# A two-layer edge network with attention: 16-bit lines, the counting mask in PSUM, messages ahead of pointer products, later bulk copies

## The edit

- The line of sources is loaded as rows, turned to unsigned 16-bit numbers on VectorE and stored to DRAM by the kernel; the line of cuts is stored as 16-bit floats. The readers of both lines take 16-bit elements.
- In the first stage TensorE multiplies a group's message ahead of its pointer products, and the scan of the group before stands ahead of the comparison `reached` on VectorE.
- The counting mask `before` is made on GpSimd ahead of the first stage, and one product with the identity puts it into PSUM bank 1, where the counting reads it; layer 2's transposes all go to bank 0.
- GpSimd's waits for the zeroed aggregates and the put indices stand ahead of its first put instead of its first fetch.
- The bulk copies of layer 2 begin at group 3; what is left over is issued beside those of groups 6 to 10.

```diff
...
@@ -66,7 +67,8 @@
     sum_table = nc.dram_tensor("sum_table", (ALL, DV), F32, kind="Internal").ap()
-    cut_line = nc.dram_tensor("cut_line", (EP,), F32, kind="Internal").ap()
+    cut_line = nc.dram_tensor("cut_line", (EP,), BF16, kind="Internal").ap()
+    src_line = nc.dram_tensor("src_line", (EP,), U16, kind="Internal").ap()
 
@@ -103,7 +105,7 @@
                     n *= k
-                words = n if dt != BF16 else (n + 1) // 2
+                words = n if dt not in (BF16, U16) else (n + 1) // 2
                 v = area[:, at[0]:at[0] + words]
@@ -126,11 +128,12 @@
         zeros = carve(8 * D)
-        cut = carve(2, GE)
-        src_row = carve(2, GE, dt=I32)
+        cut = carve(2, GE, dt=BF16)
+        src_row = carve(2, GE, dt=U16)
         top = carve(2, GE)
         featT = carve(2, GE)
-        first_free = 3 * D + 4 * TILES + 8 * D + 4 * 2 * GE
+        before = carve(GE)
+        first_free = 3 * D + 4 * TILES + 8 * D + 3 * 2 * GE + GE
         rest = arena[:, first_free:ARENA]
...
@@ -169,7 +172,7 @@
         sums = carve(2, TG, DV)
-        att_row = carve(GE, dt=I32)
+        att_row = carve(GE, dt=U16)
         scores = carve(TG, HEADS)
...
@@ -366,6 +371,7 @@
             sp.dma_start(cut_line.rearrange("(p t) -> p t", t=TILES), cut[:, 0, 0:TILES]).then_inc(cut_stored, 16)
+            sp.dma_start(src_line.rearrange("(p t) -> p t", t=TILES), src_row[:, 0, 0:TILES]).then_inc(cut_stored, 16)
             sp.wait_ge(cut_made, 2)
@@ -374,7 +380,7 @@
                          zeros[0:(NP - N) // 2, 0:2 * D].rearrange("p (r d) -> p r d", r=2)).then_inc(pads_zeroed, 16)
-            sp.wait_ge(cut_stored, 16)
+            sp.wait_ge(cut_stored, 32)
 
@@ -395,6 +401,12 @@
 
+            def bulk(g, n):
+
+                late = 3
+                pieces = [g - late] if g >= late else []
+                return pieces + [c for c in (G + g - 3 * late,) if G - late <= c < n]
+
             sp.wait_ge(a_stored, 16 * G)
@@ -409,9 +421,10 @@
                                  ).then_inc(c_cut_in[u], 16)
-                    rows = slice(g * BLOCK, min((g + 1) * BLOCK, N))
-                    sp.dma_start(node_table[rows, 2 * D:NODE], x[rows, :]).then_inc(x_copied, 16)
-                    for chunk in ((g,) if g > 1 else (g, G + g)):
+                    for chunk in bulk(g, G):
+                        rows = slice(chunk * BLOCK, min((chunk + 1) * BLOCK, N))
+                        sp.dma_start(node_table[rows, 2 * D:NODE], x[rows, :]).then_inc(x_copied, 16)
+                    for chunk in bulk(g, G + 2):
                         sp.dma_start(
@@ -486,6 +499,10 @@
                                     pattern=[[-1, P]], channel_multiplier=1).then_inc(consts_made, 1)
+            nc.gpsimd.memset(before[:], 1.0).then_inc(consts_made, 1)
+            pool.wait_ge(consts_made, 3)
+            nc.gpsimd.affine_select(out=before[:, GE - P:GE], in_=before[:, GE - P:GE], compare_op=ALU.is_gt, fill=0.0,
+                                    base=0, pattern=[[-1, P]], channel_multiplier=1).then_inc(consts_made, 1)
 
@@ -497,12 +514,6 @@
             pool.wait_ge(ptr_made, 1)
-            pool.wait_ge(puts_made, 1)
-            pool.wait_ge(agg_zeroed, 16 * G)
-            nc.gpsimd.memset(before[:], 1.0).then_inc(consts_made, 1)
-            pool.wait_ge(consts_made, 3)
-            nc.gpsimd.affine_select(out=before[:, GE - P:GE], in_=before[:, GE - P:GE], compare_op=ALU.is_gt, fill=0.0,
-                                    base=0, pattern=[[-1, P]], channel_multiplier=1).then_inc(consts_made, 1)
             for g in range(G + 2):
@@ -510,6 +521,9 @@
                 b = g - 2
+                if b == 0:
+                    pool.wait_ge(puts_made, 1)
+                    pool.wait_ge(agg_zeroed, 16 * G)
                 if b >= 0:
@@ -584,7 +598,7 @@
                     wait(act, c_root_done, g)
-                    nc.scalar.copy(featT[0:D, 1 - u, :], bank[1 - u][0:D, 0:GE]).then_inc(c_xT_made, 1)
+                    nc.scalar.copy(featT[0:D, 1 - u, :], bank[0][0:D, 0:GE]).then_inc(c_xT_made, 1)
                 if b >= 0:
@@ -689,14 +703,15 @@
 
-            dve.wait_ge(lines_loaded, 32)
+            dve.wait_ge(lines_loaded, 48)
             link(nc.vector.tensor_tensor(cut[:, 1, 0:TILES], setup[:, 0:TILES], setup_prev[:, 0:TILES], ALU.not_equal))
+            nc.vector.tensor_copy(src_row[:, 0, 0:TILES], src_i[:])
             nc.vector.tensor_scalar(cut[:, 0, 0:TILES], cut[:, 1, 0:TILES], NEG, None, ALU.mult).then_inc(cut_made, 1)
             dve.wait_ge(cut_made, 1)
             link(nc.vector.memset(top[0:D, 1, GE - 1:GE], 0.0))
             nc.vector.memset(chunk_hi[0:CH, :, P:CW], float(P)).then_inc(cut_made, 1)
 
-            dve.wait_ge(lines_loaded, 64)
+            dve.wait_ge(lines_loaded, 80)
             link(nc.vector.tensor_tensor(setup_f[0:CH, :], setup[0:CH, :], setup_prev[0:CH, :], ALU.subtract))
@@ -715,13 +730,6 @@
                 u, b = g % 2, g - 1
-                if g < G:
-                    wait(dve, *turn(a_row_in, g, 16))
-                    wait(dve, a_picked, g - 1)
-                    for h in range(2):
-                        made = nc.vector.tensor_scalar(reached[0:CH, u, h * GE:(h + 1) * GE], src_row[0:CH, u, :],
-                                                       chunk_at[0:CH, h:h + 1], None, ALU.is_ge)
-                    made.then_inc(a_reached, 1)
                 if b >= 0:
@@ -730,6 +738,14 @@
                                                  top[0:D, 1 - v, GE - 1:GE], ALU.add, ALU.max).then_inc(a_max_done, 1)
+                if g < G:
+                    wait(dve, *turn(a_row_in, g, 16))
+                    wait(dve, a_picked, g - 1)
+                    for h in range(2):
+                        made = nc.vector.tensor_scalar(reached[0:CH, u, h * GE:(h + 1) * GE], src_row[0:CH, u, :],
+                                                       chunk_at[0:CH, h:h + 1], None, ALU.is_ge)
+                    made.then_inc(a_reached, 1)
+                if b >= 0:
                     wait(dve, a_picked, b + 1)
@@ -763,9 +779,9 @@
             dve.wait_ge(ptr_made, 1)
-            dve.wait_ge(consts_made, 4)
             nc.vector.memset(featT[D:D + 1, :, :], 1.0).then_inc(c_ones_made, 1)
             link(nc.vector.memset(top[0:D, 1, GE - 1:GE], 0.0))
+            dve.wait_ge(c_mask_made, 1)
             for g in range(G):
@@ -776,7 +792,7 @@
                     counted = nc.vector.scalar_tensor_tensor(
-                        matched[:, j, lo:GE], src_row[:, u, 0:GE - lo], src_f[:, t:t + 1], before[:, lo:GE],
+                        matched[:, j, lo:GE], src_row[:, u, 0:GE - lo], src_f[:, t:t + 1], bank[1][:, lo:GE],
                         ALU.is_equal, ALU.mult, accum_out=earlier[:, t:t + 1])
@@ -967,6 +983,21 @@
                     done.then_inc(a_feat_done, 1)
+                if b >= 0:
+                    if b == 0:
+                        pe.wait_ge(centered, 1)
+                    wait(pe, a_max_done, b + 1)
+                    wait(pe, a_rows_made, b)
+                    for j in range(TG):
+                        done = nc.tensor.transpose(bank[3][:, j * D:(j + 1) * D], top[0:D, b % 2, j * P:(j + 1) * P],
+                                                   ident[0:D, 0:D])
+                    done.then_inc(a_back_done, 1)
+                if g < G:
+                    wait(pe, a_featT_made, g + 1)
+                    wait(pe, *turn(a_attr_in, g, 16))
+                    wait(pe, a_max_done, g)
+                    nc.tensor.matmul(bank[2][0:D, 0:GE], wcat[0][:], featT[:, u, :], start=True,
+                                     stop=True).then_inc(a_msg_done, 1)
                     wait(pe, a_reached, g + 1)
@@ -979,25 +1010,13 @@
                     done.then_inc(a_picked, 1)
-                if b >= 0:
-                    if b == 0:
-                        pe.wait_ge(centered, 1)
-                    wait(pe, a_max_done, b + 1)
-                    wait(pe, a_rows_made, b)
-                    for j in range(TG):
-                        done = nc.tensor.transpose(bank[3][:, j * D:(j + 1) * D], top[0:D, b % 2, j * P:(j + 1) * P],
-                                                   ident[0:D, 0:D])
-                    done.then_inc(a_back_done, 1)
-                if g < G:
-                    wait(pe, a_featT_made, g + 1)
-                    wait(pe, *turn(a_attr_in, g, 16))
-                    wait(pe, a_max_done, g)
-                    nc.tensor.matmul(bank[2][0:D, 0:GE], wcat[0][:], featT[:, u, :], start=True,
-                                     stop=True).then_inc(a_msg_done, 1)
 
             pe.wait_ge(a_stored, 16 * G)
             pe.wait_ge(ptr_made, 1)
             pe.wait_ge(puts_made, 1)
+            pe.wait_ge(consts_made, 4)
+            wait(pe, a_featT_made, G)
+            nc.tensor.matmul(bank[1][:, 0:GE], ident[:], before[:], start=True, stop=True).then_inc(c_mask_made, 1)
```

(44 more changed lines are left out.)

## The program it belongs to

```python
def _egnn_conv(x, src, dst, edge_attr, W_msg, W_edge, W_root, b):
    msg = x[src] @ W_msg + edge_attr @ W_edge
    agg = jax.ops.segment_max(msg, dst, num_segments=x.shape[0])
    agg = jnp.where(jnp.isneginf(agg), 0.0, agg)
    return agg + x @ W_root + b
c1 = leaky_relu(_egnn_conv(X, ..., W1_msg, W1_edge, W1_root, b1))
c2 = leaky_relu(_egnn_conv(c1, ..., W2_msg, W2_edge, W2_root, b2))
x = _layernorm(x + c2)
q = (x[src] @ qW); k = (x[dst] @ kW); v = (x[dst] @ vW)       # 4 heads of 24
exp_s = exp(clip(sum over a head of q * k, -10, 10))
norms = segment_sum(exp_s, src)[src]
res = segment_sum(exp_s / (norms + 1e-8) * v, src)
out = _layernorm(x + res)
```

## The kernel as it stood

| what | value |
| --- | --- |
| time, median of 3 executions | 1991.14 us (1986.64 to 1996.87) |
| the profiled execution's own time, and its span | 1998.35 us, 1996.6 us |
| busy, share of the span: GpSimd, TensorE, VectorE, ScalarE | 70%, 67%, 64%, 43% |
| mean granted TensorE clock, share of full speed | 0.826 |
| DMA: hardware queue, software queue, share of 16 engines' span | 46.1%, 24.3% |
| HBM read, written | 236.59 MB, 146.56 MB |

### Profiler output for the unedited kernel

How to read it: one execution, slowest core, us unless ns; L and a number is a source line. 1 busy time by engine, 2 the same in 40 slices (tenths; PEclk the granted TensorE clock), 3 DMA queues, 4 the chain that set the end, 5 groups by cost and what they waited for, 6 DMA issues and landing times.

```text
span 1996.6 us, 26714 instructions
## 1 busy us (share of the span) xinstructions
PE 1328.1 (67%) x7940; PEld 1014.8 (51%) x7940; DVE 1280.7 (64%) x4634; ACT 867.3 (43%) x1849; POOL 1394.7 (70%) x1215
## 2 busy tenths in 40 slices
PE   4666565555556555658998998988988988970000
PEld 2444443334334433437777777777777777760000
DVE  5777783343433343448777777778777777765997
ACT  1111111111112111126656656656666566564998
POOL 7777706777777777757777777877777777744442
PEclk9778886777877777779999999999999999995555
DMA  8999988777777777646656666666666666634775
GB/s 238 293 290 287 292 247 201 196 190 184 197 185 186 190 200 192 158 146 163 149 145 159 150 148 157 148 151 162 142 153 160 133 163 159 134 85 145 236 240 175
DMA packets 322964, 365.79 MB, mean 183 GB/s; under 512 B 159531, under 2 KB 252163, under 8 KB 322821
## 3 DMA queue, kind: packets, MB, share of 16 engines
q1 hardware_dynamic: 256965, 276.91, 46.1%
q0 software_dynamic: 65856, 87.18, 24.3%
HBM read 236.59 MB, written 146.56 MB: 192 GB/s over the span
## 4 chain that ended last, share of the span: by engine, by line
DVE 32%; PE 17%; issue 4%; ACT 2%; DMA 1%; POOL 1%; DVEq 0%; SPq 0%; ACTq 0%; POOLq 0%
DVE arena L806 8%; PE bank L1102 8%; DVE arena L920 3%; PE bank L1048 3%; DVE arena L834 3%; PE bank L1051 2%; PE bank L1062 2%; PE bank L1058 2%; DVE arena L880 2%; DVE arena L904 2%; DVE arena L837 1%; DVE arena L907 1%; DVE arena L829 1%; DVE kept_x L837 1%; DVE kept_c L849 1%
## 5 line engine op out<-in xcount | busy, mean ns | idle before, releaser
L474 POOL DMA_INDIRECT arena<-m_table,ptr x392 | 432.0, 1102 | 121.3 <-issue 117.3
L546 POOL DMA_INDIRECT sum_table<-arena,put_sum x196 | 310.3, 1583 | 97.9 <-issue 56.2
L518 POOL DMA_INDIRECT node_table<-arena x196 | 201.6, 1029 | 71.6 <-issue 57.3
L474 POOL DMA_INDIRECT arena<-node_table,dst_t x196 | 188.8, 963 | 85.2 <-issue 49.3
L773 DVE TENSOR_TENSOR arena<-bank,arena 96x512 f32<-96x512 f32 x49 | 33.6, 687 | 334.2 <-ACT arena L583 334.2
L1011 PE MATMUL bank<-ident,arena 128*96 128x128 f32 x392 | 85.3, 388 | 229.0 <-DMA arena<-m_table,ptr 228.8
L474 POOL DMA_INDIRECT kept_x<-x,arena x196 | 189.6, 967 | 59.9 <-issue 59.4
L583 ACT ACTIVATE arena<-bank 96x512 f32<-96x512 f32 x49 | 29.0, 592 | 434.0 <-PE bank L1011 434.0
L602 ACT ACTIVATE arena<-bank 96x512 f32<-96x512 f32 (+1 forms) x294 | 152.9, 537 | 145.6 <-PE bank L1051 78.9
L1011 PEld LDWEIGHTS bank<-ident,arena 128*96 128x96 f32 x392 | 70.8, 242 | 270.6 <-DMA arena<-m_table,ptr 268.5
L829 DVE TENSOR_TENSOR arena<-bank,arena 96x512 f32<-96x512 f32 x147 | 99.6, 677 | 165.8 <-ACT arena L602 165.8
(11 more groups left out here) (137 smaller groups left out, 3133.9 us busy)
## 6 DMA issues: line engine op xcount, KB each, us to landing
arena<-node_table SPq DMA_DIRECT2D x98, 576.0 KB, 4.9
node_table<-arena SPq DMA_DIRECT2D x49, 768.0 KB
arena<-src_line SPq DMA_DIRECT2D x98, 256.0 KB, 4.1
sum_table<-arena SPq DMA_DIRECT2D x51, 400.0 KB, 6.7
arena<-sum_table SPq DMA_DIRECT2D x48, 400.0 KB, 3.8
arena<-cut_line SPq DMA_DIRECT2D x98, 192.0 KB, 4.4
arena<-x_columns SPq DMA_DIRECT2D x98, 192.0 KB, 3.7
node_table<-x SPq DMA_DIRECT2D x48, 384.0 KB, 6.1
```

The source lines that it names most:

```text
L474: return pool.indirect_dma_start(out=into, out_offset=None, in_=table, in_offset=bass.IndirectOffsetOnAxis(ap=idx, axis=0)).then_inc(done, 16)
L518: pool.indirect_dma_start(out=node_table, in_=m12[:, b % 3, j, :], in_offset=None, out_offset=bass.IndirectOffsetOnAxis(ap=put_agg[:, t:t ...
L546: pool.indirect_dma_start(out=sum_table, in_=sums[:, b % 2, j, :], in_offset=None, out_offset=bass.IndirectOffsetOnAxis(ap=put_sum[:, t:t ...
```

## Timing with the edit

Run time went down by 4.0%.

The changed kernel takes 1912.55 us (median of 4 executions, 1911.31 to 1916.37) against 1994.01 us of the kernel before, run beside it: a ratio of 0.9599, with a 95% interval of 0.9578 to 0.9621. The profiled execution's span is 1914.6 us, 82.0 us less than before.

The account below looks back on a forecast made before the run. The prediction took transfers (5.6 us a group), then GpSimd (5.1), to bound the first stage, and GpSimd to be busy or issuing throughout layer 2. Its terms, 20 + 24 + 4 = 48 us off, gave 1943 us, range 1905 to 1983.

Parts of the forecast that it names:

- First stage: First stage: transfers set the pace at 5.6 us a group, 16-bit lines take 12% of the bytes off; 20 us less.
- The order of products and scan: First stage: the new order has room; if it starved the scan, 0.3 us more a group would make 2006 us.
- The bound of the first stage: First stage: transfers fall to 4.9 us a group, GpSimd at 5.1 becomes the limit; at best 25 us off.
- Layer 2's transfers: Layer 2: if two-SBUF-input counting slows GpSimd, the PSUM mask returns up to 48 us; 24 taken.
- the halving: Layer 2: of up to 0.98 us a group, 48 us, from the PSUM mask, the prediction took half, 24 us.
- the 964 taken as floor: Layer 2: the first stage's fetch time, 964 ns, set against a fetch of 1148 ns and a put of 1024.
- Layer 2's start: First 30 us of layer 2: earlier fetches and later bulk copies may return 4 us.
- The third stage: Third stage: it keeps its time.

## Afterwards

### Why the prediction was right in direction and too small

The prediction was 1943 us, 48 us less than before; the kernel came 81 us lower, 1912.55 us. That is still within the stated range, 1905 to 1983, but near its end, and the first stage did not get there in the way that was forecast. The main cause of the outcome is two gains of about 39 us each. One lies in layer 2, where GpSimd's indirect transfers are no longer held up by VectorE's counting (a fetch takes 959 ns instead of 1148); the other in the first stage, where a loop of waits around the source line set the pace, 5.83 us a group, and now GpSimd does, 5.0 us. About 8 us come from layer 2's start, and 4 us were lost in the third and fourth stages.

- **First stage, forecast 20 us, measured 38.9: the step failed.** It said that transfers set the pace, because the DMA engines were busy 98% of the time, and that fewer bytes would help in proportion. But with the 32-bit lines put back and the new order kept, the same bytes moved at 329 GB/s instead of 289, and a group took 5.0 us instead of 5.8: the DMA engines had room at a busy share near 1. What paced the stage was a chain of waits over two groups: the line lands, 6.1 us; comparison; scan; cut line and store, issued in SyncE's program order; next line, 11.9 us later. In the old kernel, with nothing but the line's load issued one group earlier, VectorE no longer waited for the line and layer 2's first fetch moved from 300 to 281 us, not to 261: GpSimd's own fetches were slower there (1064 ns instead of 964), which fits the rest but was not run apart.
- **The order of products and scan, for which the sum had no term: failed.** The prediction only said that the stage has room for it. With the new order and 32-bit lines layer 2 began at 268 us, with the old order and 16-bit lines at 269, with both at 261. Either one brings the loop down to about GpSimd's own pace, so the two gains do not add.
- **The bound of the first stage, "at best 25 us": mis-sized.** It set 5.6 us a group, at the rate of a window that reached past GpSimd's last fetch, against GpSimd's 5.1. From 100 to 240 us the stage ran 24 groups, 5.83 us each, and the changed kernel 28, 5.0 us each; over 49 groups that is 41 us. The stage's end against GpSimd's would have given it too: layer 2 began 47.9 us behind the last fetch, and after the change it begins 11.8 us behind it.
- **Layer 2's transfers, forecast 24 us of at most 48, measured 39.4: right mechanism, mis-sized by the halving.** Nearly the whole of what was thought possible came. The fetch fell from 1148 to 959 ns, below the 964 taken as floor; the put fell from 1024 to 982 only, as an undisturbed put takes 0.98 us, and 964 was no floor for it. Together that is 4 x (0.189 + 0.042) = 0.92 us a group, 45 us over 49 groups; longer waits for the rows that ScalarE copies (8.7 us in 300 instead of 4.9) took some of it back. With the mask read from SBUF again, and nothing else changed, the kernel took 1951.49 us, 39 more, and a fetch 1121 ns.
- **Layer 2's start, forecast 4 us, measured 7.8: in part luck.** With the bulk copies back at the first group, the first put came 24.6 us behind the first fetch instead of 17.5, because TensorE waited 9.4 us for the first two groups' fetches instead of 2.9; the kernel took 9 us more, with executions that overlap the changed kernel's. But TensorE's clock has a part in it: over the start the granted clock was 0.51 of full speed in the kernel before (25.3 us, TensorE having waited 7.3 us for the first fetches) and 0.68 in the changed one (17.5 us, after 2.9 us). With the old order put back in the first stage and the later copies kept, it was 0.52 (22.9 us, after 4.4 us). So near the lower of the clock's two levels (1.2 and 2.4 GHz) the start became 2.4 us shorter, not 7.8.
- **Not forecast:** 16-bit lines help layer 2 too. With 32-bit lines it was 18.5 us longer, its puts waiting 20.4 us in 280 us for rows instead of 7.8, while a fetch landed 5.5 us after its issue instead of 4.1.
- **The third stage, forecast unchanged,** took 4.1 us more with the fourth. Over the five experiments the two spread from 1135 to 1143 us, so no cause is read into that.

Putting back one part at a time cost 39 (mask), 27 (lines), 12 (order) and 9 us (copies), 87 together against the 81 measured. The parts do not stand apart: the lines act in both stages, and 5.4 of the order's 12 us lie in layer 2's start, at the lower clock.

### What to carry to other kernels

A DMA busy share near 1 does not show that transfers are the limit: look for the transfer whose landing an engine waits for, follow what has to happen until that buffer's next load is issued, and compare the round trip with the pace. When GpSimd issues indirect transfers all the time, look in the timeline for those that take longer than the rest and what VectorE runs beside them; here moving one operand to PSUM was worth 39 us, while the widest counting itself stayed at 738 ns (742 before). Bound a stage's gain by the end of the stage against the end of its next limit, not by a pace from a window that reaches past it.

### What the runs showed of the hardware

- An indirect fetch that GpSimd issues took 0.94 to 0.99 us undisturbed, and 1.44 us on average (up to 2.4) where VectorE's counting with two SBUF inputs overlapped it (kernel before, 450 to 700 us); with one of the two inputs in PSUM 0.97 us.
- A one-source 32-bit comparison from SBUF to SBUF did it too, at a price that hung on the kernel: a fetch on which it fell took 1.36 us against 0.94 with the line issued one group earlier, 1.01 in the kernel before and 1.03 in the changed kernel with 32-bit lines. With the 16-bit comparison of the changed kernel it took 0.97.
- The mean DMA busy share (it adds up the times of packets, so it can pass 1) stood at 1.03 at 289 GB/s in the kernel before, at 1.04 at 305 GB/s with the line issued one group earlier, and at 1.07 at 329 GB/s in the changed kernel with 32-bit lines, for the same kinds of transfers.
